# By-half sums: GpSimd adds the two key halves of every second pair of heads in the second layer's first softmax pass

### What does this kernel compute?

```python
def attention(x, ctx, Wq, Wk, Wv, Wo, bo, heads):     # 20 heads of 8 channels
    q = fq_sym(x @ Wq); k = fq_sym(ctx @ Wk); v = fq_sym(ctx @ Wv)
    ...
    scores = jnp.einsum('bhnd,bhmd->bhnm', q, k) * dh ** (-0.5)
    w = jax.nn.softmax(scores, axis=-1)
    w = fq_zero(w)        # scale: the largest weight of the whole tensor / 255
    out = jnp.einsum('bhnm,bhmd->bhnd', w, v)
    ...
```

### Which lines change?

In every odd unit u of the pass (a = 2, first pass), GpSimd waits for the exponentials of the unit and adds columns 256 to 511 to columns 0 to 255, for both heads, in place in `E`: one instruction of 128 x 2 x 256 f32. A `pv` task then waits for GpSimd's semaphore instead of for the bank release of its second unit. For the two heads of the odd unit (k = 2, 3) it issues the j = 0 matmul alone; for the two heads of the even unit (k = 0, 1) both. A task has 6 matmuls where it had 8. The planner and the order of all tasks are untouched.

```diff
--- before.py
+++ after.py
@@ -442,6 +442,11 @@
     return l == 1 or b == B - 1
 
 
+def by_half(key):
+
+    return key[0] == 2 and not key[1] and key[3] % 2 == 1
+
+
 def summed(key):
 
     return key[0] >= 2 and not key[1]
@@ -505,6 +510,7 @@
     pv_no = counts(plan, {"pv": 1})
     rd, rd_key = ring_of(plan, "even")
     even_no = counts(plan, {"even": 1})
+    half_no = counts(plan, {"exp": lambda k: int(by_half(k))})
     xn_no = counts(plan, {"xn": 1})
     rstd_no = counts(plan, {"rstd": 1})
     split_no = counts(plan, {"projq": lambda k: int(k[0] < 2), "projk": lambda k: int(k[0] < 2),
@@ -643,6 +649,7 @@
         free = [sem(f"bank_free{i}") for i in range(8)] + [sem(f"pair_free{i}") for i in range(4)]
         pv_used = sem("pv_used")
         rounded = sem("rounded")
+        halved = sem("halved")
         var_in = [sem(f"var_in{b}") for b in range(B)]
         rstd_in, xn_in = sem("rstd_in"), sem("xn_in")
         part1 = sem("part1")
@@ -775,6 +782,12 @@
             g.tensor_copy(identb[:, :], ident[:, :]).then_inc(made, 1)
             pool.wait_ge(made, 3)
             for stage, key in plan:
+                if stage == "exp" and by_half(key):
+                    i, n = ex[stage, key] % RING, half_no[stage, key]
+                    drained(pool, stage, key)
+                    g.tensor_tensor(E[:, i:i + 2, 0:N], E[:, i:i + 2, 0:N], E[:, i:i + 2, N:2 * N], ALU.add
+                                    ).then_inc(halved, 1)
+                    pool.wait_ge(halved, n + 1)
                 if stage == "band":
                     for k in range(2):
                         drained(pool, "turn", (3, "k", 0), k)
@@ -1125,6 +1138,8 @@
                     units = [(a, rnd, b, u) for u in range(n * g, n * g + n)]
                     if rnd:
                         pe.wait_ge(rounded, even_no["even", units[-1]] + 1)
+                    elif by_half(units[-1]):
+                        pe.wait_ge(halved, half_no["exp", units[-1]] + 1)
                     else:
                         drained(pe, "exp", units[-1], slots(key) - 1)
                     if sums:
@@ -1145,12 +1160,15 @@
                             last = mm(p[64 * k:64 * k + 64, 0:N], lhs, src[:, ring[0], N * k:N * k + N],
                                       start=first, stop=final)
                     else:
+                        half = [by_half(units[k // 2]) for k in range(4)] if a == 2 else [False] * 4
                         for j in range(2):
                             for k in range(4):
+                                if j and half[k]:
+                                    continue
                                 lhs = (selS[:, g, :] if sums else V0[:, b % 2 * 2 + j, 4 * g + k, :] if a < 2
                                        else V1[:, 2 * b + j, 4 * g + k, :])
                                 last = mm(p[32 * k:32 * k + 32, 0:N], lhs, src[:, ring[k], N * j:N * j + N],
-                                          start=first and j == 0, stop=final and j == 1)
+                                          start=first and j == 0, stop=final and (j == 1 or half[k]))
                     last.then_inc(pv_used, 1)
                 elif stage == "rows":
                     a, b = key
```

### What does the profiler show before the change?

The page is one execution under the profiler, slowest core; times in us unless marked ns, Lnnn a source line. Parts: engine busy times, 40 slices in busy tenths (PEclk is TensorE's granted clock), DMA queues, the critical chain, the costliest instruction groups (busy, mean ns, idle before and its releaser), DMA issues.

```text
span 577.4 us, 10436 instructions
## 1 busy us (share of the span) xinstructions
PE 462.1 (80%) x3929; PEld 321.3 (56%) x3929; DVE 330.1 (57%) x694; ACT 313.3 (54%) x519; POOL 64.7 (11%) x153
## 2 busy tenths in 40 slices
PE   5566777789999889898656988668988389589998
PEld 3433445556568668787322433334547266468887
DVE  6388636686456362337998551265674692665332
ACT  7711473247665554534204877789984148795221
POOL 8150000000001043022000000000011500001000
PEclk9886899899999998899755677856568689699999
DMA  3667332533120400003000000000000000000000
GB/s 99 107 117 201 88 65 58 95 74 77 24 70 3 91 3 1 2 0 86 1 1 1 1 2 1 1 1 1 2 2 1 0 3 1 1 2 1 13 11 24
DMA packets 16916, 19.22 MB, mean 33 GB/s; under 512 B 2032, under 2 KB 14676, under 8 KB 16868
## 3 DMA queue, kind: packets, MB, share of 16 engines
q1 hardware_dynamic: 16868, 18.56, 14.7%
HBM read 14.45 MB, written 3.85 MB: 32 GB/s over the span
## 4 chain that ended last, share of the span: by engine, by line
PE 53%; DVE 20%; ACT 10%; issue 7%; DMA 6%; POOL 2%; SPq 1%; ACTq 0%; DVEq 0%; POOLq 0%
PE bank L1152 7%; ACT E L1333 7%; DVE k_rg L1563 6%; PE bank L1208 6%; PE bank L1209 6%; PE bank L1220 5%; DVE mx L1563 4%; PE bank L1097 3%; PE bank L1177 3%; PE bank L1145 3%; DMA q_parts<-k_rg 3%; PE bank L1106 3%; PE bank L1065 2%; PE bank L1197 2%; PE bank L1114 1%
## 5 line engine op out<-in xcount | busy, mean ns | idle before, releaser
L1333 ACT ACTIVATE E<-bank,qs 128x1024 f32<-128x1024 f32 (+1 forms) x120 | 109.3, 988 | 17.7 <-PE bank L1097 13.4
L1563 DVE TENSOR_REDUCE mx<-bank 128x4 f32<-128x1024 f32 (+1 forms) x60 | 59.2, 1036 | 19.6 <-PE bank L1065 19.5
L1563 DVE TENSOR_REDUCE k_rg<-bank 128x4 f32<-128x1024 f32 (+1 forms) x60 | 58.8, 1040 | 18.1 <-PE bank L1051 15.4
L1333 ACT ACTIVATE E<-bank 128x1024 f32<-128x1024 f32 (+1 forms) x60 | 49.4, 881 | 16.5 <-PE bank L1106 11.7
L736 POOL TENSOR_SCALAR ve<-mv 128x2 f32<-128x2 f32 x24 | 6.5, 271 | 452.7 <-DVE mv L1409 452.6
L1585 DVE TENSOR_SCALAR kx_rg<-E 128x1024 bf16<-128x1024 f32 (+1 forms) x60 | 35.4, 603 | 23.3 <-ACT E L1333 18.9
L1208 PE MATMUL bank<-hA,F1A 128*128 128x256 f32 x160 | 48.2, 382 | 0.2 <-ACT hB L1273 0.2
L1209 PE MATMUL bank<-hB,F1B 96*128 96x256 f32 x160 | 47.7, 378 | 0.0
L1300 ACT COPY Q<-bank 128x768 bf16<-128x768 bf16 x28 | 22.0, 809 | 45.6 <-PE bank L1026 45.6
L1097 PE MATMUL bank<-Q 11*128 11x256 bf16 x320 | 32.3, 353 | 11.1 <-ACT E L1333 5.7
L1065 PE MATMUL bank<-k_rg,Q 125*128 125x256 bf16 x160 | 26.2, 307 | 17.8 <-DVE mx L1563 7.9
(11 more groups left out here) (198 smaller groups left out, 878.3 us busy)
## 6 DMA issues: line engine op xcount, KB each, us to landing
Q<-q_parts SPq DMA_DIRECT2D x24, 240.0 KB
q_parts<-k_rg SPq DMA_DIRECT2D x8, 240.0 KB, 4.4
k_rg<-k_parts SPq DMA_DIRECT2D x8, 160.0 KB
k_parts<-k_rg SPq DMA_DIRECT2D x5, 240.0 KB, 3.4
k_rg<-k_parts SPq DMA_DIRECT2D x4, 240.0 KB
k_rg<-k_parts SPq DMA_DIRECT2D x8, 80.0 KB
F1A<-in_L_xattn_ff_w SPq DMA_DIRECT2D x1, 640.0 KB, 4.9
F1A<-in_L_xattn_Wff SPq DMA_DIRECT2D x1, 640.0 KB, 4.3
```

The lines of the kernel that those rows point to most:

```text
L1333: A(E[:, i % RING:i % RING + n, :], src, ACT.Exp, scale=SCALE if a < 2 else qs[:, a - 2, 8:9]).then_inc(*done)
L1563: V.tensor_reduce(dst, src, X, ALU.max, negate=True).then_inc(*release(stage, key))
```

### What were the times without the change?

| what | value |
|---|---|
| median of 3 runs | 583.21 us |
| the profiled execution, own time | 579.4 us |
| its span in the trace | 577.4 us |
| TensorE matmul busy | 462.1 us (80%) |
| VectorE busy | 330.1 us (57%) |
| ScalarE busy | 313.3 us (54%) |
| GpSimd busy | 64.7 us (11%) |
| TensorE share of the chain that ended last | 53% |
| granted TensorE clock, mean | 0.846 of full speed |
| first pass of a = 2, first to last sum matmul | 314.9 to 368.4 us |

### What was predicted before the run?

The prediction had TensorE and ScalarE taking turns in this pass, with GpSimd's addition as a new step between them. Waits of 4 x 0.8 and 5 x 0.3 us, less about 1 us, added about 4 us: 587 us, range 579 to 596.

### What happened to the run time?

Slower: a run takes 1.7% more time than it did.

With the change the kernel takes 589.96 us (median of 4 runs, 588.98 to 590.74); the kernel before, run beside it, 580.77 us (577.59 to 584.85). The ratio is 1.0168, with a 95% interval of 1.0125 to 1.0211: slower, by 9.2 us in the medians. Ratios leave out executions over 1.5% above the fastest of their kernel, while medians are over all executions, so a ratio can differ a little from the quotient of the medians.

A forecast was written before the change was run, and what follows sets the result against it.

The forecast's parts named there:

- The two matmuls taken away shorten nothing: In the pass's 20 sum tasks: no TensorE time from removing two of eight matmuls; heads 0 and 1 set the length.
- The addition takes an estimated 1.1 us: GpSimd's step between exponentials and sums: about twice a fill of the same size, 1.2 us with the extra hand-over.
- Four waits of 0.8 us and five of 0.3 us: Sum tasks where TensorE waits for ScalarE, plus some five with under 1.2 us of slack: 4.7 us of added time.
- slack behind the pass: After the pass: slack there takes back about 1 us of the 4.7 us, leaving about 4 us.
- The slack that was read: Between exponentials and sums where TensorE comes late: 2.0 us in one case, said to hide the addition.
- The granted clock stays as it is, or stays up: TensorE's clock in the pass: staying up was the strongest way to no loss; chance of faster by over 1% 0.07.
- The price given for a clock that stays up: Five sum tasks at 1.07 instead of 1.93 us: 4.3 us saved, outweighing the hand-overs, ending near 581 us.

### Why was the prediction right on the direction and short on the size?

The forecast was 587 us, within 579 to 596 us, and 4 us of loss; measured were 589.96 us and a loss of 9.2 us. Slower by over 1% had a chance of 0.38 in it, less than the 0.55 for within 1%, so the outcome was not the one it held most likely.

The main cause of the 9.2 us is the place of GpSimd's addition: it stands between the exponentials and the sums, and TensorE, which works in order, can't start the products of the next units before those sums. With the same additions and matmuls, but the addition made one unit earlier so that it runs beside ScalarE's next exponentials, the kernel took 583.38 us instead of 589.96 us. With the addition doubled it took 601.12 us. With it cut from 1.26 us to 0.22 us it took 583.34 us.

- The two matmuls taken away shorten nothing, since the four heads run side by side in columns of their own and two of them keep both key halves: right. A task of six matmuls took 1.06 us at the full clock where one of eight had taken 1.07 us, and with the matmuls left out and no addition at all the kernel took 580.14 us against 580.81 us (ratio 0.9940 to 1.0008). The Trainium skill, "TensorE: Matmul & The Clock Gate", part 3 (Measured speedup vs the span model), has the span of matmuls packed into one array as that of one matmul plus about 4 ns for each further tile; by that rule, leaving tiles idle beside a full one gives next to nothing back, and the trace agrees with 1.06 against 1.07 us.
- The addition takes an estimated 1.1 us, 1.2 us with the hand-over: it took 1.264 us, and about 1.4 us with the 0.13 us before it. Near; the measured time is a sixth above the estimate. The Trainium skill, "GPSIMD Engine Reference", section 3.1, gives about 2.6 cycles an element for an addition of two tensors; at the 1.2 GHz that it reckons with, that is an estimate of 1.11 us for 512 elements before any fixed cost, and the measured 1.264 us lies 0.15 us over it.
- Four waits of 0.8 us and five of 0.3 us, less 1 us for slack behind the pass, make 4 us: right that the addition costs where TensorE waits for ScalarE, wrong in number and price, and near in its sum by luck. In the trace of the change 7 of 20 additions are on the chain in full, 8.9 us, and an eighth holds up the sums without being named there. The slack that was read was that of a TensorE running late. Once the addition is in the ring of exponentials, addition, sums and next products, every second task has none while the ring runs, and the ring repeats every 6.19 us. At an equal clock this path cost 4 to 5 us, as worked out below, so it isn't the term that left the forecast 5 us short.
- The granted clock stays as it is, or stays up because a quarter of the matmuls is gone and makes the kernel faster: this is the step that failed. The clock went the other way, and the forecast had no term for a clock that falls. In the profiled executions the pass had a mean granted clock of 0.74 before and 0.53 after, and 19 of 20 sums took 1.92 us. Over the whole span the clocks were 0.821 to 0.846 before (38 runs, median 0.838) and 0.817 to 0.820 after (4 runs, median 0.8185). The price given for a clock that stays up doesn't add up either: 4.3 us saved on 587 us is about 583 us, not 581 us.
- How the 9.2 us divide: about half is bare path and about half goes with the clock. For the path, in two profiles at an equal clock in the pass, 0.53, the kernel with the early addition was 4.9 us shorter there than the change. Over the whole kernel, two runs of the change at a clock of 0.820 took 588.98 and 590.21 us, where the kernel before took 584.58 us at 0.821 and the kernel with the early addition 584.09 us at 0.821. For the clock, a line through the 38 runs of the kernel before has 2.8 us for each 0.01 of its mean clock, hence 5.5 us for 0.838 to 0.8185. Carried on a little below the clocks that it was drawn through, the line leaves 3.2 to 4.5 us for the path in the four runs of the change. It leaves 0.5 us on average for the early addition and 0.1 us for the short one (10 runs each). As these are measured in different ways they need not add up exactly.
- What lowers the clock stays open. That the gaps in front of the sums do it is likely, not shown: with the early addition the median clock was back at 0.834, but with the addition late and all eight matmuls kept it was 0.8255, on four runs that spread from 0.814 to 0.833, and with the addition cut short and six matmuls it was 0.8275.
- The forecast time, 587 us, came closer than the forecast difference, and that is luck: 4 us was added to a median of 583.21 us that in more runs is 580.8 us.

### What carries over to other kernels?

Before work is moved to an idle engine, ask whether the busiest engine, which takes its instructions in order, has to wait for the result. Here 25 us of additions on an idle GpSimd cost 9 us because they sat inside a ring, and 0 to 2.5 us one unit earlier. Matmuls that run side by side in column groups are worth only what the longest group is worth. Where the old profile shows no wait, the slack may only be there because another engine is late; so add a new step to the whole repeating cycle, and don't only count the waits that the old profile names. And give the clock a term of its own, in both directions: here about half of the loss goes with it.

### What did the runs show of the hardware?

- GpSimd's f32 addition of 128x512 took 1262 to 1267 ns in all 20 cases of the change, with VectorE and ScalarE busy beside it; with one and the same tensor for both operands 1037 ns; with 128x16 elements 220 ns.
- Mean granted clock and time go together from run to run of one unchanged kernel: 584.58 us at 0.821 and 578.54 us at 0.846. In single profiles the pass was at 0.74 before and at 0.64 with the short addition and all eight matmuls, though the two kernels took the same time within the noise (580.81 and 581.51 us). So two profiles alone don't say what a change did to the clock.
- Seven additions are on the chain both in the change (clock 0.53 in the pass) and in the kernel with all eight matmuls (0.63). This suggests that the order of the work sets which additions are on the path, and that the clock comes on top.
